# Routed gate and up as three float32r products, with the weights split ahead of time

## What was changed

- Gate and up become split products: 24 float32r matmuls of 352 columns a tile instead of 8 float32 ones. The rows' high part is made by ScalarE, their low part by a new VectorE subtraction (`slots_low`).
- The gate and up weights of all 7 experts are split during the tower blocks, in 22 chunks of 896 columns, one to a group: GpSimd fetches and stores them, ScalarE makes the high part, VectorE the low part. Both parts go to DRAM. The high parts are then loaded whole into SBUF (`wgh`); the low part of a tile's expert (1408 KB) is fetched for each tile into one of two buffers, once the gate and up of the tile two before is done.
- Rows are turned two tiles ahead, after the down product. The down weights stay whole in SBUF (`wdn`), and only VectorE waits for their last parts.
- Elsewhere: the DRAM buffer is cleared during the blocks, the running sums of the routing go by doubling steps instead of one at a time, the routing's steps stand closer together, the bias additions are placed otherwise, and semaphores are merged.

```diff
@@ TensorE
             def gate_up(i, j, half, base):
                 if half == 0:
-                    pe.wait_ge(xT1_ok, i * 2 + (j + 1))
+                    pe.wait_ge(xsl_ok, i * 2 + (j + 1))
+                    pe.wait_ge(lo_in[j % 2], i * 16 + 16 * (j // 2 + 1))
                 pe.wait_ge(h_ok, i * 4 + (2 * j + half + 1))
                 for k in range(2):
                     for kc in range(KD):
-                        mm = pe.matmul(gub[2 * half + k][:, 0:FH], xT1[j % 2][:, kc, :],
-                                       wall[:, ds(base + ((k * KD + kc) * FI + half * FH), FH)],
-                                       start=(kc == 0), stop=(kc == KD - 1))
+                        at = (k * KD + kc) * FI + half * FH
+                        mm = split_product(gub[2 * half + k][:, 0:FH],
+                                           ((xsh[j % 2][:, kc, :], xsl[j % 2][:, kc, :]),
+                                            (wgh[:, ds(base + at, FH)], lo[j % 2][:, at:at + FH])),
+                                           kc == 0, kc == KD - 1)
                 mm.then_inc(gu_done, 1)
...
-            pe.wait_ge(wall_in, 16 * (NE + 1))
+            pe.wait_ge(wgh_in, 16 * NE)
             pe.wait_ge(pad_ok, 1)
-            pe.wait_ge(so_ok, 2 * NG)
 
             def routed(i, j, more=True):
                 e = expert(i, j)
                 gate_up(i, j, 0, e)
-                if more:
-                    turn_slots(i, j + 1)
+                if isinstance(i, int) and i * 2 + j == 0:
+                    pe.wait_ge(so_ok, 2 * NG)
                 gate_up(i, j, 1, e)
                 if not isinstance(i, int) or 2 * i + j > 0:
                     down_routed(i, j - 1)
+                if more:
+                    turn_slots(i, j + 2)
                 turn_h(i, j)
@@ VectorE
+            def slots_low(i, j):
+
+                dve.wait_ge(xsh_ok, i * 2 + (j + 1))
+                dve.tensor_tensor(xsl[j % 2][:].rearrange("p a n -> p (a n)"), xb[:, 0:D],
+                                  xsh[j % 2][:].rearrange("p a n -> p (a n)"), ALU.subtract).then_inc(xsl_ok, 1)
+                metadata(i, j)
...
+            def routed(i, j, more=True):
+                products(i, j, lambda: down_high(i, j))
+                down_low(i, j)
+                if more:
+                    slots_low(i, j + 2)
+                hidden_low(i, j)
...
+            def weights_low(c, b):
+                low(p_hi, c + 1, px[b][:], ph[:], pl[:], p_lo)
@@ ScalarE
+            def weights_high(l, u):
+
+                act.wait_ge(px_in[(u - 1) % 2], l * 32 + 16 * ((u - 1) // 2 + 1))
+                act.wait_ge(p_out, l * (32 * NG) + 32 * (u - 1))
+                alone(act)
+                act.activation(ph[:], px[(u - 1) % 2][:], ACT.Copy).then_inc(p_hi, 1)
@@ GpSimd, in the blocks
+            def weights_out(c):
+
+                pool.wait_ge(p_lo, c + 1)
+                alone(pool)
+                for part, whole in ((ph, wg_hi), (pl, wg_lo)):
+                    pool.dma_start(whole[:, ds(c * CW, CW)], part[:].bitcast(F32)).then_inc(p_out, 16)
+
+            def weights_in(c, b):
+                pool.dma_start(px[b][:], d["wgu"][:, ds(c * CW, CW)]).then_inc(px_in[b], 16)
...
+            with pool.Fori(1, NL - 1) as l:
                 for u in range(NG):
                     residual(l, l * NG + u, u % 2)
+                    weights_out(l * NG + (u - 2))
+                    weights_in(l * NG + u, u % 2)
+                    clear(l, u)
@@ SyncE
+            def low_load(b, r):
+
+                e = sp.value_load(uei[0:1, ds(r, 1)], min_val=0, max_val=NE - 1) * GW
+                sp.dma_start(lo[b][:].bitcast(F32), wg_lo[:, ds(e, GW)]).then_inc(lo_in[b], 16)
...
             sp.wait_ge(sgu_done, FIC * NG)
-            sp.dma_start(wall[:, EW + early_cols:2 * EW], d["we"][1][:, early_cols:EW]).then_inc(wall_in, 16)
+            low_load(0, 0)
+            sp.dma_start(wdn[:, LATE[1]:LATE[2]], d["wdn"][:, LATE[1]:LATE[2]]).then_inc(wdn_in, 16)
+            sp.wait_ge(init_in, 16 * (NG - 1))
+            low_load(1, 1)
...
+            def ahead(i, xs_too):
+
+                for b in range(2):
+                    sp.wait_ge(gu_done, i * 4 + (2 * b + 2))
+                    low_load(b, i * 2 + (b + 2))
+                    if xs_too:
+                        sp.wait_ge(tu_done, i * 2 + (b + 3))
+                        sp.wait_ge(meta_ok, i * 2 + (b + 3))
+                        xs_load(b, i * 2 + (b + 4))
@@ VectorE, routing
-            for t in range(NT):
-                step(dve.tensor_tensor(tot[:, t + 1, :], counts[:, t, :], tot[:, t, :], ALU.add))
...
+            for src, dst, k in ((tot, run, 1), (run, tot, 2), (tot, run, 4), (run, tot, 8)):
+                step(dve.tensor_tensor(dst[:, 8:8 + NT, :], src[:, 8:8 + NT, :], src[:, 8 - k:8 + NT - k, :], ALU.add))
```

More of the change, by code:

```diff
@@ L50 @@
 MU = T // P
-EW = KD * FI * 2 + FIC * D
+GW = KD * FI * 2
+DW = FIC * D
+EW = GW + DW
+NC = 22
+CW = NE * GW // NC
+LATE = (EW, EW + (NG - 1) * GT * D, EW + NG * GT * D)
 GU = 2 * FI
@@ L58 @@
 LG = 4
+ZS = 2
+ZN = (NL - 1) * NG * ZS
 def build(nc, d, out):
@@ L98, in build @@
         hn = beneath(("hn", [P, NT * D]), dt=F32)
+        zero, px0, px1 = beneath(("zero", [P, DX]), ("px0", [P, CW]), ("px1", [P, CW]), dt=F32)
+        _, ph, pl = beneath(("px_room", [P, DX + 2 * CW]), ("ph", [P, CW]), ("pl", [P, CW]))
+        px = [px0, px1]
         hx = sb("hx", [P, NT * DX])
@@ L241, in build @@
         _, rT = beneath(("rT_room", [P, EW]), ("rT", [P, NT, KD, P]), dt=F32)
-        wall = sb("wall", [P, NE * EW])
-        _, hhTh = beneath(("hhTh_room", [P, GT * KD * P]), ("hhTh", [P, FIC, P]))
+        wdn = sb("wdn", [P, NE * DW])
+        wgh = sb("wgh", [P, NE * GW], F32R)
+        _, xsl0, hhTh, xsl1 = beneath(("h_room", [P, FIC * P]), ("xsl0", [P, KD, P]), ("hhTh", [P, FIC, P]), ("xsl1", [P, KD, P]))
+        xsl = [xsl0, xsl1]
         h = beneath(("h", [P, FIC * P]), dt=F32)
@@ L247, in build @@
         sgT = [sb(f"sgT{i}", [P, GN]) for i in range(2)]
-        ys = beneath(*((f"ys{i}", [P, D]) for i in range(2)), dt=F32)
+        wdl1 = beneath(("wdl1", [P, FIC, D]))
         hsh = [sb(f"hsh{i}", [P, GN], F32R) for i in range(3)]
@@ L251, in build @@
         hhTl = beneath(("hhTl", [P, FIC, P]))
+        _, *ys = beneath(("hhTl_room", [P, FIC * P]), *((f"ys{i}", [P, D]) for i in range(2)), dt=F32)
         hsr = [sb(f"hsr{i}", [P, GN]) for i in range(3)]
         xs = [sb(f"xs{i}", [P, DX]) for i in range(2)]
-        xT1 = [sb(f"xT1_{i}", [P, KD, P]) for i in range(2)]
+        xsh = [sb(f"xsh{i}", [P, KD, P], F32R) for i in range(2)]
+        run = beneath(("run", [P, 8 + NT, 8]), dt=F32)
         lg = sb("lg", [P, NT, 8])
@@ L275, in build @@
         ended = sb("ended", [P, NR, NE - 1])
-        nun = sb("nun", [P, 8])
-        off = sb("off", [P, 9])
+        nun = sb("nun", [P, 12])
+        offr = sb("offr", [P, 12])
+        off = offr[:, 3:12]
         offs = sb("offs", [P, 9])
@@ L290, in build @@
         wsr = sb("wsr", [P, EW])
-        wdh1, wdl1 = beneath(("wdh1", [P, FIC, D]), ("wdl1", [P, FIC, D]))
+        lo0, wdh1 = beneath(("lo0", [P, GW]), ("wdh1", [P, FIC, D]))
+        lo = [lo0, lo1]
         wshh = sb("wshh", [P, EW], F32R)
         wdh, wdl = [wdh0, wdh1], [wdl0, wdl1]
-        cst, cst_ok, waited = sem("cst"), sem("cst_ok"), sem("waited")
-        ids_in, ids_step, gathered = sem("ids_in"), sem("ids_step"), [sem(f"gathered{g}") for g in range(NG)]
+        cst_ok, waited = sem("cst_ok"), sem("waited")
+        ids_in, gathered = sem("ids_in"), [sem(f"gathered{g}") for g in range(NG)]
         vec_in, rows_in, rows_ok, aw_in = sem("vec_in"), sem("rows_in"), sem("rows_ok"), sem("aw_in")
@@ L328, in build @@
         o_done, h2_ok, bo_ok = sem("o_done"), sem("h2_ok"), sem("bo_ok")
-        ln2p, ln2p_std, ln2p_ok = sem("ln2p"), sem("ln2p_std"), sem("ln2p_ok")
-        rw_in, io_ok, rt_done, rT_ok, l_done = sem("rw_in"), sem("io_ok"), sem("rt_done"), sem("rT_ok"), sem("l_done")
+        ln2p_ok = sem("ln2p_ok")
+        io_ok, rt_done, rT_ok, l_done = sem("io_ok"), sem("rt_done"), sem("rT_ok"), sem("l_done")
         rt_step, pe_exp, hots_ok, cnt_done, slots_ok = sem("rt_step"), sem("pe_exp"), sem("hots_ok"), sem("cnt_done"), sem("slots_ok")
         zero_in, scattered, hx_ok = sem("zero_in"), sem("scattered"), sem("hx_ok")
-        sh_in, shh_ok, sh_ok, wall_in, pad_ok = sem("sh_in"), sem("shh_ok"), sem("sh_ok"), sem("wall_in"), sem("pad_ok")
+        sh_in, shh_ok, sh_ok, wgh_in, wdn_in = sem("sh_in"), sem("shh_ok"), sem("sh_ok"), sem("wgh_in"), sem("wdn_in")
+        px_in, p_hi, p_lo, p_out = [sem(f"px_in{i}") for i in range(2)], sem("p_hi"), sem("p_lo"), sem("p_out")
+        lo_in, xsl_ok, pad_ok = [sem(f"lo_in{i}") for i in range(2)], sem("xsl_ok"), sem("pad_ok")
         xh_ok, xls_ok, sgu_done, ssg_ok, hp_ok = sem("xh_ok"), sem("xls_ok"), sem("sgu_done"), sem("ssg_ok"), sem("hp_ok")
@@ L446, in _ @@
```

(194 more changed lines are left out.)

151 lines of the change are left out of this document (71 added, 80 removed).

## What the kernel has to compute

```python
# 2048 tokens, width 256. 6 tower blocks, one attention with kernel features (16 heads of 64),
# then a mixture of a shared expert and 7 routed experts, two per token:
def _expert(h, g, u, d):
    return jnp.einsum('...i,hi->...h', jax.nn.silu(h @ g.T) * (h @ u.T), d)   # inner width 704
shared_out = _expert(x, sg, su, sd)
probs = jax.nn.softmax(x @ wr.T + rb, axis=-1)
scores, idx = jax.lax.top_k(probs, 2)
scores = scores / scores.sum(axis=-1, keepdims=True)
w = jnp.sum(scores[..., None] * jax.nn.one_hot(idx, 7, dtype=x.dtype), axis=-2)
out = shared_out
for e in range(7):
    out = out + w[..., e:e + 1] * _expert(x, rg[e], ru[e], rd[e])
# whole: h = tower(x); h = h + attn(layernorm(h)); h = h + ffn(layernorm(h))
```

## The kernel as it stood

| what | value |
|---|---|
| median of 3 runs | 1467.68 us (1465.85 to 1468.67) |
| profiled execution | 1465.85 us, span 1464.1 us |
| TensorE busy | 1395.4 us, 95% of the span |
| VectorE busy | 1037.8 us, 71% |
| ScalarE busy | 720.3 us, 49% |
| GpSimd busy | 437.2 us, 30% |
| chain that ended last | PE 88%, DVE 4%, ACT 3%, DMA 2%, issue 1% |
| gate and up (L979) matmul | 196.5 us busy over 38 tiles |
| idle of TensorE before L979 | 12.7 us, nearly all in one piece |
| window 20 to 730 us (tower blocks): TensorE, VectorE, ScalarE busy | 696.50, 551.01, 406.95 us |
| window 1200 to 1300 us (routed tiles): ScalarE, GpSimd busy | 31.66, 20.19 us |

### One profiled run, no edit

The page is one execution under the profiler, slowest core; times in us unless marked ns, Lnnn a source line. Parts: engine busy times, 40 slices in busy tenths (PEclk is TensorE's granted clock), DMA queues, the critical chain, the costliest instruction groups (busy, mean ns, idle before and its releaser), DMA issues.

```text
span 1464.1 us, 24385 instructions
## 1 busy us (share of the span) xinstructions
PE 1395.4 (95%) x8204; PEld 1205.2 (82%) x8205; DVE 1037.8 (71%) x1973; ACT 720.3 (49%) x1373; POOL 437.2 (30%) x368
## 2 busy tenths in 40 slices
PE   3999999999999999999998999999999699999996
PEld 3899999999999999999786778887888477777775
DVE  3677877877877877887887977787463366666664
ACT  2565566565565565565233836677432133333332
POOL 5422122122122122143286713434036022112212
PEclk9999999999999999999999999999899899999999
DMA  7200100100100100000243720000714322222121
GB/s 200 110 1 30 44 1 30 43 0 29 43 0 29 43 0 29 30 1 1 72 146 135 228 84 23 27 29 7 294 64 144 116 36 32 33 36 36 29 36 22
DMA packets 35700, 83.89 MB, mean 57 GB/s; under 512 B 5344, under 2 KB 25440, under 8 KB 32320
## 3 DMA queue, kind: packets, MB, share of 16 engines
q1 hardware_dynamic: 24720, 62.48, 11.9%
q0 software_dynamic: 10928, 20.73, 6.7%
HBM read 54.08 MB, written 20.72 MB: 51 GB/s over the span
## 4 chain that ended last, share of the span: by engine, by line
PE 88%; DVE 4%; ACT 3%; DMA 2%; issue 1%; POOL 0%; POOLq 0%; DVEq 0%; ACTq 0%
PE bank L688 21%; PE bank L690 20%; PE bank L689 20%; PE bank L979 13%; PE bank L869 4%; PE bank L987 2%; PE bank L682 1%; PE bank L834 1%; PE bank L675 1%; PE bank L860 1%; ACT hTr L1082 1%; DMA wall<-in_we 1%; PE bank L840 1%; DVE hTl L1455 1%; ACT hTh L1085 1%
## 5 line engine op out<-in xcount | busy, mean ns | idle before, releaser
L1455 DVE TENSOR_TENSOR hTl<-hTr,hTh 128x512 fp32r<-128x512 f32 x192 | 201.9, 1075 | 71.4 <-ACT hTh L1085 71.3
L688 PE MATMUL bank<-w2h,hTh 128*128 128x256 f32 x768 | 221.4, 288 | 2.2 <-DVE w2l L1455 1.6
L506 POOL TENSOR_TENSOR ares<-an,rows_mem 128x1024 f32<-128x1024 f32 x24 | 85.6, 3568 | 455.4 <-DVE an L1423 454.9
L690 PE MATMUL bank<-w2h,hTl 128*128 128x256 f32 x768 | 217.2, 283 | 0.0
L689 PE MATMUL bank<-w2l,hTh 128*128 128x256 f32 x768 | 217.1, 283 | 0.0
L1082 ACT ACTIVATE hTr<-bank,colv 128x512 f32<-128x512 f32 x192 | 131.9, 687 | 162.4 <-PE bank L690 161.1
L979 PE MATMUL bank<-wall,xT 128*128 x608 | 196.5, 467 | 12.7 <-issue 12.7
L979 PEld LDWEIGHTS bank<-wall,xT 128*128 128x128 f32 x608 | 110.9, 192 | 63.6 <-issue 14.7
L688 PE MATMUL bank<-aTh,w1h 128*128 128x512 f32 x384 | 150.0, 391 | 0.1
L689 PE MATMUL bank<-aTl,w1h 128*128 128x512 f32 x384 | 149.7, 390 | 0.0
L690 PE MATMUL bank<-aTh,w1l 128*128 128x512 f32 x384 | 149.5, 389 | 0.0
(11 more groups left out here) (268 smaller groups left out, 3378.0 us busy)
## 6 DMA issues: line engine op xcount, KB each, us to landing
wall<-in_we SPq DMA_DIRECT2D x6, 2176.0 KB, 15.7
w1r<-in_w1T SPq DMA_DIRECT2D x6, 1024.0 KB, 4.9
w2r<-in_w2T SPq DMA_DIRECT2D x6, 1024.0 KB, 4.8
slots_x<-rows_mem POOLq DMA_DIRECT2D x38, 130.0 KB, 5.1
xs<-slots_x SPq DMA_DIRECT2D x38, 130.0 KB, 2.5
hnTh<-hnh SPq DMA_DIRECT2D x32, 128.0 KB, 2.0
hnTl<-hnl SPq DMA_DIRECT2D x32, 128.0 KB, 2.1
tok_hl<-stg POOLq DMA_DIRECT2D x16, 256.0 KB, 2.4
```

The source lines that it names most:

```text
L506: pool.tensor_tensor(ares[b][:], an[b][:], ln1row[:, 0, ds(l * D, D)].unsqueeze(1).to_broadcast([P, GT, D]), ALU.mult)\
L688: pe.matmul(dst, wh, xh, start=first, stop=False, skip_group_check=shared)
L690: return pe.matmul(dst, wl, xh, start=False, stop=last, skip_group_check=shared)
L1455: dve.tensor_tensor(part, whole, high_part, ALU.subtract).then_inc(ok, 1)
```

## Expected

The prediction took TensorE to bound the routed tiles, with VectorE near it after the change. It summed 1467.7 - 36 (tiles) - 7 (hole before them) - 5 (other mended holes) + 2 (splitting) = 1422 us, range 1404 to 1445.

## On the chip

The edit saved 3.4% of the run time.

The changed kernel takes 1416.76 us (median of 4 runs, 1416.07 to 1417.67); the kernel before took 1466.76 us (median) in the same comparison. The ratio is 0.9656, with a 95% interval of 0.9639 to 0.9672: 50 us less. The profiled execution has a span of 1414.5 us, where the one before had 1464.1.

The account below looks back on a forecast made before the run.

Parts of the forecast that it names:

- The routed tiles: Routed tiles: 24 float32r matmuls take 3.8 us in place of 5.16, a tile about 6.8 us; 38 tiles save 34 to 38 us.
- VectorE's part in the 6.8 us: Routed tiles: with the new subtraction VectorE needs about 6.6 us a tile, as TensorE does, so together about 6.8 us.
- The low parts from DRAM: Routed tiles: fetching 1408 KB of low parts takes 6.7 us a tile; two buffers give each fetch about 9 us.
- The other side that was named: Routed tiles: low fetches take 8.5 us each and TensorE waits for every one; about 1485 us; chance of slower 0.08.
- The hole before the first tile: Before the first routed tile: the 12.42 us hole shrinks by 7 us, TensorE waiting only for the first low part.
- The rest: Outside the routed tiles: mended holes at first embedding, clearing and routing sums give about 5 us; splitting costs about 2 us.
- the splitting in the blocks: Blocks: splitting costs about 2 us, since TensorE is the full engine there and VectorE and ScalarE have room.

## Looking back

### Why the prediction was right

The kernel was forecast at 1422 us, 46 us faster, within 1404 to 1445. It takes 1416.76 us, 50 us faster. That the two are so near is in part luck: one term gave 4.5 us more than forecast and another 2.5 us less. Term by term:

- **The routed tiles, forecast 34 to 38 us: 37.6 measured, and this is the main cause.** The step was that 24 float32r matmuls of 352 columns take 3.8 us in place of 5.16 for 8 float32 ones, at the rate of the 512-column products elsewhere in the kernel, and that VectorE, almost as full, lets a tile take 6.8 us. They take 3.9 us, and a tile takes 6.81 us on the mean of 36, where it took 7.75. With only the plain float32 product put back, everything else as changed, a tile took 7.71 us and the kernel 1451.5 us: 34 us of the 50 are the cheaper product. The new order of the tile, the fetches of low parts and the new subtraction together make up the 0.04 us between 7.75 and 7.71. VectorE's part in the 6.8 us is not borne out: TensorE is busy for all of the window from 1200 to 1300 us and VectorE for 79.93 us of it, 5.4 us a tile, and TensorE's own work alone is 3.9 us and 2.84 us of down product and turnings. The 37.6 us also hold 2.3 us of the first tile, where the closed hole helped: TensorE's granted clock was 0.50 in the first 4 us of the tiles and 0.59 in the next 2 after the hole of 12.42 us, and is 0.57 and then 1.00 now.
- The Trainium skill, "FP8 and Floating Point Precision", section "TensorE Precision Notes", says that a true float32 product is made in four passes through the array, of high and low parts. The trace agrees: a float32 matmul of 352 columns took 5.16 / 8 = 0.64 us in a tile of before, four times 0.16 us, and the changed kernel makes three products of the four.
- **The low parts from DRAM, forecast to fit: they do.** They were priced at 6.7 us from a weight fetch of the blocks, with about 9 us of room. They land in 5.7 us (median) while the DMA share of the window rises from 0.22 to 0.79, and TensorE has no idle time in that window. The other side that was named, a fetch of 8.5 us for every tile and a slower kernel, did not come; one fetch, the second, took 9.0 us.
- **The hole before the first tile, forecast 7 us less: 11.5 less, the term most out of size.** The forecast held that the first low part is asked for as late as the last weights were, and that TensorE would wait for it. It is asked for late (1134.46 us), but TensorE still has shared down products to run until 1139.4 us, and the part lands at about 1140.2 us (5.7 us after it was asked for), so those hide nearly all of the fetch; 0.96 us of idle time is left of 12.42. With the waits for the down weights and the shared output put back, the hole is 8.67 us and the kernel 1425.29 us; with the late fetches held back to 1127 us besides, as before, 14.85 us and 1429.63 us. So it was mostly the chain of waits for the down weights and through VectorE. The weights of the first expert, asked for at 1128.92 us and landed 9.0 us later in the kernel before, were in SBUF at 1137.9 us, before TensorE fell idle at 1140.0 us; the last part, of the second expert, landed only at 1145.9 us. What the earlier fetches give without those waits no run shows.
- **The rest, forecast 5 us of gain from the start, the clearing and the routing, less 2 us for the splitting in the blocks: 0.5 us measured, the step that failed.** The mended start works: TensorE turns the third group's rows at 45.79 us instead of 50.71. It is all lost again in the first block. There VectorE splits the second weight matrix, and GpSimd does the two elementwise steps of its residual at nearly the same time as before. The two traces, before and after:

```profile
44.21 5.57 DVE L1455 TENSOR_TENSOR hTl<-hTr,hTh 128x512 fp32r<-128x512 f32 x3 [0.66 <-ACT hTh L1085]
49.71 1.21 DVE L1460 CAST w2h<-w2r 128x2048 fp32r<-128x2048 f32 x1
50.95 2.29 DVE L1455 TENSOR_TENSOR w2l<-w2r,w2h 128x2048 fp32r<-128x2048 f32 x1
...
43.40 2.42 POOL L506 TENSOR_TENSOR ares<-an,rows_mem 128x1024 f32<-128x1024 f32 x1 [0.45 <-POOL rows_mem L499]
46.07 2.56 POOL L511 TENSOR_TENSOR ares<-ares,rows_mem 128x1024 f32<-128x1024 f32 x1 [0.26 <-POOL ares L506]
```

```profile
44.45 3.94 DVE L1546 CAST w2h<-w2r 128x2048 fp32r<-128x2048 f32 x1
48.41 4.32 DVE L1541 TENSOR_TENSOR w2l<-w2r,w2h 128x2048 fp32r<-128x2048 f32 x1
...
44.90 2.39 POOL L548 TENSOR_TENSOR ares<-an,rows_mem 128x1024 f32<-128x1024 f32 x1
47.47 3.12 POOL L553 TENSOR_TENSOR ares<-ares,rows_mem 128x1024 f32<-128x1024 f32 x1 [0.18 <-POOL ares L548]
```

  The split of the matrix takes 8.3 us instead of 3.5, since VectorE now comes to it while GpSimd is at its residual. It is done at 52.73 us, only 0.5 us earlier than before (53.24 us). In the kernel before VectorE was held by the same two GpSimd steps, but one piece of work sooner: three subtractions of hidden rows, of 0.69 us each when alone, took 5.57 us, and GpSimd was done at 48.6 us, before the split began. GpSimd itself has not come earlier. Its step ahead of these waits for the transfer of a row vector and ends at 42.95 us before and 43.37 us after, and in the changed kernel it then fills a tile with zeros and starts its first store, so the residual ends at 50.6 us. With one weight split in place of 22 the cast, begun at 46.75 us, took 3.37 us, the subtraction, begun at 50.15 us when GpSimd was done, 2.29 us, and TensorE's wait was 5.8 us all the same.

  TensorE's wait for `w2l` grows from 1.6 to 6.0 us. After it the granted clock is 0.50, that is 1.2 GHz, until about 59 us, where it was 1.00 before:

```profile
54.00:58.00 4.00, 4.00 (x21) 4.00 (x20) 4.00 (x7) 0.00 (x0) 3.06 (x1) 0.50 0.13 51
```

  The work from there to the next turning takes 61.24 - 52.79 = 8.45 us instead of 59.16 - 53.30 = 5.86. By the next group the 4.9 us of early start have become 2.0 us of delay, about 4.4 us by the longer wait and 2.6 by the clock. The delay grows only to 2.4 us by the last turning in the blocks: the groups between take the same time as before, about 27 us each, so the splits of the routed weights in them are nearly hidden. What the splitting costs, forecast at 2 us, comes after the blocks: with 21 of the 22 splits left out the kernel took 1412.33 us, 4.4 less, of which 0.3 us fell between the fourth and the last turning in the blocks and 3.6 us at the wait of the next point.

  The Trainium skill, "SBUF — State Buffer", section "Who interferes with whom", says that VectorE and GpSimd share a pair of ports as an exclusive lock, which a cast in a two-port mode, or an instruction with two SBUF inputs beside a GpSimd one that reads SBUF, can wait for. The rows agree with that rule: the cast ends 1.1 us after GpSimd's first step (48.39 against 47.29 us) and the subtraction 2.1 us after its second (52.73 against 50.59 us), each about its own time when alone, 1.21 and 2.29 us. That the overlap is the cause is read from the traces; no run moved GpSimd's work away from it.
- A second loss in that term is the wait for the first key features, 8.9 us instead of 6.2. It ends with a maximum over all partitions on GpSimd, which came 5.6 us after VectorE's part was ready at 799.45 us; in the kernel before it came 3.0 us after it. With one weight split in place of 22 that wait was 5.3 us, and the kernel 1412.33 us. Why GpSimd comes so late was not settled: in the traces of the kernel before, the changed one and the one with a single split it sat idle for 5.9 to 7.3 us between its bias addition and the maximum, so the addition, which now ends at 797.8 instead of 793.9 us, may be what holds it. At that maximum the changed kernel is 5.3 us behind (805.09 against 799.83 us), at the first turning for the routing 2.0 us (1020.63 against 1018.64 us), and when TensorE falls idle before the routed tiles it is 0.5 us ahead.

### What to carry to other kernels

Where TensorE is full and takes plain float32, splitting both operands into high and low float32r parts pays if the splitting can be done once, ahead, on engines with room: here it cut a product from 5.16 to 3.9 us a tile, and 1408 KB of low parts fetched for each tile stayed hidden behind 6.8 us of work. Before a stage, let each engine wait only for what it reads itself: with waits of the full engine for down weights that only VectorE reads, and for the shared output, put back before the first tile, this kernel took 8.5 us more, where all the other mended chains gave 0.5 us. An earlier start is not kept by itself; look at what the other engines are doing at the new time, and whether their work has come earlier too.

### What the runs showed of the hardware that was not expected

Two VectorE instructions of 1.21 and 2.29 us took 3.94 and 4.32 us when GpSimd's elementwise work fell on them, and together with the slower clock after the wait (0.50 instead of 1.00 for about 6 us) a start that was 4.9 us earlier came out 2.0 us later one group on. Transfers of 249 GB/s at a DMA share of 0.79 did not slow TensorE's tile: with the plain product it took 7.71 us beside 220 GB/s and 7.75 us beside the 34 GB/s of the kernel before. A register address on the moving operand left float32r matmuls of 352 columns at 0.16 us each, the rate of those with fixed addresses.
